# Gram-Schmidt rows repeated over the partitions through off-chip memory, in the expert stage of a four-layer kernel

## The diff under test

The row of each step is no longer made by a matmul. At the end of its body of a tile, SyncE waits until VectorE has updated `uvt`, stores all 64 vectors to off-chip memory (64 KB), waits until that has landed, and loads the two rows of the next step back, each repeated over 32 partitions, into a new tile `uv_row`. ScalarE's squared norm and VectorE's dot products and update read `uv_row` in SBUF where they read PSUM. ScalarE's square moves from behind Gelu slice 3 to behind slice 5, and VectorE's update moves behind the low part of the next tile's input (`a_xlo`). The copy that made `sel` is gone. Row 0 is fetched ahead of the loop. The scratch memory for dynamic DMA is set to 8192.

```diff
-    put("pick", ...)
+        uv_dram = nc.dram_tensor("uv_dram", (2, A_TILES + 1, D), F32, kind="Internal").ap()
-        sel = sb("sel", [2 * R, 2, R])
+        uv_row = sb("uv_row", [2 * R, D])
 # SyncE
+            def uv_rows(i):
+
+                sp.dma_start(uv_dram[:, 0:R, :], uvt[:, :]).then_inc(s["gs_out"], 16)
+                sp.wait_ge(s["gs_out"], apart(sp, i * 16 + 48))
+                for a in range(2):
+                    sp.dma_start(uv_row[a * R:(a + 1) * R, :],
+                                 uv_dram[a, bass.ds(i, 1), :].to_broadcast([R, D])).then_inc(s["gs_row"], 16)
+
             def a_tiles(e):
                 g0, g1 = bounds(sp, 0, e)
                 with sp.Fori(g0, g1) as g:
                     piece_in(g + 1)
                     a_store(g)
                     a_next(g + 1)
-
+                    sp.wait_ge(s["gs_step"], g + 1)
+                    uv_rows(g + 1)
+
+            sp.wait_ge(s["turned"], 4)
+            sp.wait_ge(s["gs_out"], 32)
+            sp.dma_start(uv_dram[:, 0:R, :], uvt[:, :]).then_inc(s["gs_out"], 16)
+            sp.wait_ge(s["gs_out"], 48)
+            for a in range(2):
+                sp.dma_start(uv_row[a * R:(a + 1) * R, :], uv_dram[a, 0:1, :].to_broadcast([R, D]))\
+                    .then_inc(s["gs_row"], 16)
 # TensorE
-                        if f == 3:
-                            pe.wait_ge(s["gs_sel"], apart(pe, g + 1))
-                            pe.matmul(ps[0:2 * R, 6, 0:D], sel[:, :, :], uvt[:, :], start=True, stop=True)\
-                                .then_inc(s["gs_row"], 1)
 # ScalarE
-                        if f == 3:
-                            act.wait_ge(s["gs_row"], g + 1)
-                            act.activation(ps[0:2 * R, 7, 0:D], ps[0:2 * R, 6, 0:D], ACT.Square,
+                        if f == 5:
+                            act.wait_ge(s["gs_row"], g * 32 + 32)
+                            act.activation(ps[0:2 * R, 7, 0:D], uv_row[:, :], ACT.Square,
                                            accum_out=gs[:, 0:1]).then_inc(s["gs_norm2"], 1)
 # VectorE
-            def gs_select(i):
-                dve.tensor_copy(sel[:, :, :], k("pick")[0:2 * R, :].rearrange("p (a j) -> p a j", a=2)
-                                [:, :, bass.ds(i, 1)].to_broadcast([2 * R, 2, R])).then_inc(s["gs_sel"], 1)
-
             def gs_dot(i):
-                dve.wait_ge(s["gs_norm2"], i + 1)
-                dve.tensor_tensor_reduce(junk, ps[0:2 * R, 6, 0:D], uvt, 1.0, 0.0, ALU.mult, ALU.add,
+                dve.wait_ge(s["gs_row"], i * 32 + 32)
+                dve.tensor_tensor_reduce(junk, uv_row[:, :], uvt, 1.0, 0.0, ALU.mult, ALU.add,
                                          gs[:, 1:2]).then_inc(s["gs_dot"], 1)
...
-                dve.scalar_tensor_tensor(uvt, ps[0:2 * R, 6, 0:D], gs[:, 6:7], uvt, ALU.mult, ALU.add)\
+                dve.scalar_tensor_tensor(uvt, uv_row[:, :], gs[:, 6:7], uvt, ALU.mult, ALU.add)\
                     .then_inc(s["gs_step"], 1)
...
             def a_tile(g):
-                dve.wait_ge(s["gs_step"], g)
-                gs_select(g)
                 finish("a", g, xb[:, :, :], 1e-12)
                 for j in range(FC // 2):
                     dve.wait_ge(s["a_gelu"], g * (FC // 2) + j + 1)
                     split_hidden(j, s["a_hi"], g * (FC // 2) + j + 1, s["a_split"])
                     if j == 2:
                         gs_dot(g)
+                a_xlo(g + 1)
                 gs_step(g)
-                a_xlo(g + 1)
 # set-up
-    nc = bacc.Bacc("TRN2", target_bir_lowering=False, num_devices=1)
+    nc = bacc.Bacc("TRN2", target_bir_lowering=False, num_devices=1, dynamic_dma_scratch_size=8192)
```

## What the kernel has to compute

```python
def _L0_cond_ref(...):                      # expert layer
    h = jax.nn.gelu(jnp.einsum('bsh,bhi->bsi', input_tensor, Wi_b) + bi_b[:, None, :], approximate=False)
    o = jnp.einsum('bsi,bih->bsh', h, Wo_b) + bo_b[:, None, :]
    r = o + input_tensor
    mu = jnp.mean(r, axis=-1, keepdims=True)
    var = jnp.mean(jnp.square(r - mu), axis=-1, keepdims=True)
    y = (r - mu) * jax.lax.rsqrt(var + LN_EPS)
    return y * g_b[:, None, :] + be_b[:, None, :]

def gram_schmidt(X):                        # X is U, then V: 256 x 32
    r = X.shape[1]
    Q = X
    for i in range(r):
        q = Q[:, i]
        q = q / (jnp.linalg.norm(q) + EPS)
        Q = Q.at[:, i].set(q)
        coeffs = q @ Q[:, i + 1:]
        Q = Q.at[:, i + 1:].add(-jnp.outer(q, coeffs))
    return Q
...
U_o = gram_schmidt(U)
V_o = gram_schmidt(V)
basis = U_o @ V_o.T
```

## Baseline

| | |
|---|---|
| measured time, median of 3 runs | 1987.28 us (1983.16 to 1991.57) |
| profiled execution, span | 1986.9 us |
| TensorE busy | 1643.5 us, 83% |
| VectorE busy | 1553.0 us, 78% |
| ScalarE busy | 887.9 us, 45% |
| GpSimd busy | 965.9 us, 49% |

### Profiler output for the unedited kernel

The page is one execution under the profiler, slowest core; times in us unless marked ns, Lnnn a source line. Parts: engine busy times, 40 slices in busy tenths (PEclk is TensorE's granted clock), DMA queues, the critical chain, the costliest instruction groups (busy, mean ns, idle before and its releaser), DMA issues.

```text
span 1986.9 us, 47644 instructions
## 1 busy us (share of the span) xinstructions
PE 1643.5 (83%) x15209; PEld 1524.9 (77%) x15210; DVE 1553.0 (78%) x2949; ACT 887.9 (45%) x1606; POOL 965.9 (49%) x863
## 2 busy tenths in 40 slices
PE   3999999999678989888888888898888885666764
PEld 2998898888568878888888888888888875566664
DVE  6888888888578888888888888888888874777553
ACT  2454555454244544444444545444444443543232
POOL 1555545555454454444535444544444432876344
PEclk9999999999779999999999999999999997888887
DMA  7222212221332222222222222222222301232111
GB/s 227 88 89 80 91 46 85 87 85 42 104 90 59 56 61 58 63 63 63 63 63 62 65 58 61 60 53 66 61 63 63 69 6 43 74 84 69 42 38 42
DMA packets 235426, 136.36 MB, mean 69 GB/s; under 512 B 155759, under 2 KB 223625, under 8 KB 234889
## 3 DMA queue, kind: packets, MB, share of 16 engines
q1 hardware_dynamic: 226153, 127.14, 23.9%
q10 hardware_dynamic: 9248, 8.92, 1.6%
HBM read 107.16 MB, written 28.84 MB: 68 GB/s over the span
## 4 chain that ended last, share of the span: by engine, by line
DVE 29%; PE 25%; issue 24%; POOL 15%; DMA 2%; DVEq 1%; ACT 1%; SPq 1%; POOLq 1%; ACTq 0%
PE ps L343 8%; POOL stage L1665 7%; PE ps L345 6%; PE ps L344 6%; DVE hid_h L1221 6%; DVE stage L1388 4%; DVE hid_l L1216 3%; POOL rstd L1586 3%; DVE shared L1378 3%; PE ps L725 2%; DVE amax L1393 2%; POOL xm L1672 2%; DVE stats L1229 2%; DVE shared L1351 1%; DVE xm L1351 1%
## 5 line engine op out<-in xcount | busy, mean ns | idle before, releaser
L1216 DVE TENSOR_TENSOR hid_l<-hid,hid_h 128x512 fp32r<-128x512 f32 x319 | 287.5, 901 | 10.9
L1586 POOL TENSOR_TENSOR rstd<-vare,minus_half 128x2 f32<-128x2 f32 x134 | 97.4, 727 | 369.4 <-DVE vare L1238 369.0
L343 PE MATMUL ps<-wc_hi,hid_h 128*128 128x256 f32 x676 | 208.6, 309 | 79.0 <-DVE hid_l L1216 79.0
L1686 POOL TENSOR_TENSOR stage<-stage,amax 128x1024 f32<-128x1024 f32 x64 | 125.3, 1957 | 286.8 <-DVE amax L1393 286.8
L1221 DVE CAST hid_h<-hid 128x512 fp32r<-128x512 f32 x319 | 173.1, 543 | 95.7 <-ACT hid L942 44.3
L343 PE MATMUL ps<-xh,wc_hi 128*128 128x256 f32 x720 | 219.2, 304 | 22.6 <-DVE wc_lo L1216 17.1
L343 PE MATMUL ps<-wb_hi,hid_h 128*128 128x256 f32 x512 | 169.8, 332 | 60.4 <-DVE hid_l L1216 60.4
L344 PE MATMUL ps<-xl,wc_hi 128*128 128x256 f32 x720 | 211.4, 294 | 0.0
L345 PE MATMUL ps<-xh,wc_lo 128*128 128x256 f32 x720 | 211.1, 293 | 0.0
L343 PEld LDWEIGHTS ps<-wc_hi,hid_h 128*128 128x128 f32 x676 | 138.2, 204 | 88.4 <-DVE hid_l L1216 88.2
L345 PE MATMUL ps<-wc_hi,hid_l 128*128 128x256 f32 x676 | 200.8, 297 | 0.0
(11 more groups left out here) (255 smaller groups left out, 5347.1 us busy)
## 6 DMA issues: line engine op xcount, KB each, us to landing
stage<-fside_Bx16xSxS SPq DMA_DIRECT2D x128, 256.0 KB, 3.9
ada<-emb_dram SPq DMA_DIRECT2D x128, 128.0 KB, 2.9
xin<-x SPq DMA_DIRECT2D x144, 64.0 KB, 2.1
l_out<-yout SPq DMA_DIRECT2D x35, 256.0 KB, 2.3
out<-stage SPq DMA_DIRECT2D x140, 64.0 KB, 1.9
stage<-l_out ACTq DMA_DIRECT2D x34, 256.0 KB, 2.7
stage<-L_cond_Wi SPq DMA_DIRECT2D x8, 1024.0 KB, 4.9
stage<-L_cond_Wo SPq DMA_DIRECT2D x8, 1024.0 KB, 7.2
```

Of the source, the lines that this page charges most:

```text
L343: pe.matmul(o, lhs[0], rhs[0], start=first, stop=False)
L1216: return dve.tensor_tensor(out_t, whole, high.bitcast(F32), ALU.subtract)
L1586: pool.tensor_tensor(to[:, :], of[:, :], minus_half[:, :], ALU.pow).then_inc(sem_rstd, 1)
L1686: pool.tensor_tensor(v, v, amax[:, p, :].rearrange("q (h o) -> q h o", o=1).to_broadcast([P, NH, S]), ALU.subtract).then_inc(s["b_sub"], 1)
```

## On the chip

Run time went up by 10.7%.

The changed kernel takes 2200.43 us (median; 2197.11 to 2205.89) against 1988.41 us before, measured beside it: 1.107 times as long, 95% interval 1.105 to 1.109, or 212 us more. The profiled execution's span is 2204.1 us, 217 us over that of before.

The account below looks back on a forecast made before the run. The prediction took a closed loop through SyncE's row fetch to bound the expert stage: 18.4 instead of 12.91 us a tile, 33 x 5.5 = 181 us more, the removed matmul hidden. It forecast 2165 us, range 2105 to 2230.

Parts of the forecast that it names:

- TensorE sets the pace before: Expert stage, kernel before: TensorE sets the pace, one tile starting 12.91 us after the other.
- The loop is closed, and ScalarE's and GpSimd's part plus SyncE's part up to the end of the input loads is 12.58 us: Expert tile: after a 0.7 us square, from the last two Gelus to the end of four input loads takes 12.58 us.
- VectorE can't make its last split without the row, and TensorE stalls behind it: Expert tile: VectorE can't reach its last split without the row, so TensorE stalls in its second layer; period 18.4 us.
- The store has landed after 2.1 us, as a 64 KB load does, and the waits between make up 0.3 us: SyncE's queue: the store of the 64 vectors lands in 2.1 us, like a 64 KB transfer; waits between add about 0.3 us.
- The sum: 18.4 us a tile, 33 x 5.5 = 181 us: Expert stage: 0.7 + 12.58 + 2.1 + 0.62 + 2.1 + 0.3 = 18.4 us instead of 12.91, adding 33 x 5.5 = 181 us.
- Changes of expert keep about their extra: Changes of expert, where weights are converted, should keep about the extra time they have in the kernel before.
- A lower TensorE clock behind the idle stretches could add some: Expert stage: a lower TensorE clock behind idle stretches could add some time; no size given.
- The removed matmul is worth 20 us but is hidden: Expert stage: removing the repeated row's matmul gives back about 34 x 0.6 = 20 us, hidden in the new idle time.
- strongest case for the other side: Register and input loads overlap the wait, rows arrive in time, TensorE stays the limit: 1967 us; chance of faster 0.05.

## Review

### Why the prediction was right, and where a term was off

**The main cause.** The changed kernel is 212 us slower because the row of each Gram-Schmidt step arrives at the end of a closed loop through SyncE, ScalarE and GpSimd. SyncE fetches it behind its other issues of the tile; those begin only when GpSimd has split its weight piece; GpSimd gets there only after ScalarE has normalised the tile; and ScalarE normalises only after the square, which waits for the row of the step before. One round took 19.03 us in ordinary tiles, where a tile took 12.91 us before. What shows it: with the same store and the same loads issued by ScalarE, outside that loop, the kernel took 1991.1 us instead of 2200.4; with everything issued by SyncE as in the change, but nobody waiting for the rows, 2011.5 us; and with the store and its landing taken out of the loop, the period fell by 3.4 us and the time by 108 us. All these kernels keep the other parts of the change (the square behind Gelu slice 5, the update behind the low part of the next input, the scratch memory for dynamic DMA), so the 212 us are not theirs.

The predicted steps one by one:

- *TensorE sets the pace before.* Right: 12.91 us a tile, granted clock 0.99 in 150 to 500 us, and hardly a wait of TensorE in an ordinary tile.
- *The loop is closed, and ScalarE's and GpSimd's part plus SyncE's part up to the end of the input loads is 12.58 us.* Right: 12.75 us in the changed kernel (256.93 to 269.68 us). The square in front of it took 0.42 us, not 0.7.
- *VectorE can't make its last split without the row, and TensorE stalls behind it.* Right: over 25 tiles VectorE waited 146.0 us for the row, and TensorE 116.2 us for splits, up to 4.9 us at a time.
- *The store has landed after 2.1 us, as a 64 KB load does, and the waits between make up 0.3 us.* This term was too small. From the store's issue to the row loads' issue it took 3.54 us. The issue itself takes 0.65 us, where the issue of a weight piece takes 0.35, and SyncE then waited another 2.6 us on average (64.5 us in 25 tiles). The trace of the kernel before held no such store followed by a wait; the time of a load was put in its place. The row loads came out a little shorter, 2.52 us for 2.72.
- *The sum: 18.4 us a tile, 33 x 5.5 = 181 us.* Added to the 1987 us of before this makes 2168 us; the forecast was put at 2165, 35 us under the 2200.4 measured. A tile took 19.03 us, 6.12 more than before, and 33 x 6.12 = 202 us. On top of its 6.12 us the first period adds 1.8 us (TensorE waits 5.0 us in it for input loads held up by the fetch of row 0), the seven changes of expert 0.33 us each, and start and end of the stage 4.0 and 3.2 us, which the sum had left out: together 213 us, as in the two profiles.
- *Changes of expert keep about their extra.* Right: 5.1 us before, 5.4 us after.
- *A lower TensorE clock behind the idle stretches could add some.* It came, but added nothing that can be seen. Over 150 to 650 us the granted clock was 0.84 on average. In a tile followed through, TensorE ran at the lower level of its clock, 1.2 GHz, for 4.6 us behind a stall of 4.65 us, and then at 2.4 GHz. Windows of the changed kernel (length, busy us of PE and PEld (x instructions), DVE, ACT, POOL, then the granted clock, DMA share, GB/s):

```profile
258.98:263.60 4.62, 4.62 (x21) 4.62 (x22) 4.07 (x9) 0.23 (x1) 3.95 (x5) 0.50 0.00 0
263.90:273.20 9.30, 9.30 (x78) 9.10 (x78) 3.65 (x10) 3.69 (x7) 1.31 (x3) 1.00 0.24 74
```

  At 0.50 its 21 matmuls started 0.21 us apart, against 0.12 us later, so it lost about 2 us a tile. It had finished all it could do at 273.5 us and waited 4.77 us for the next split at 278.26, so the loss lay in idle time; behind that stall the clock was 0.50 again. "TensorE: Matmul & The Clock Gate" of the Trainium skill (section "Part 1: The HAM clock gate") names the same two levels and calls the low one the default, from which activity releases the engine. The trace agrees, with 0.50 right behind the stall and 1.00 later.
- *The removed matmul is worth 20 us but is hidden.* The size is right: with constant rows and no transfers in the loop, the periods from the second on sum to 20.2 us less than before. That kernel also lacks VectorE's copy that fed the matmul and has the update moved; what each of these gave was not separated. But that kernel as a whole was only 9 us faster (1975.9 against 1984.7 us), because fetching row 0 ahead of the loop still cost 5.5 us in the first tile, and the stages behind took 4 us longer, unexplained. So the strongest case for the other side, that the rows arrive in time and TensorE stays the limit at 1967 us, was not reached even with rows that cost nothing in the loop.

What the prediction did not name is the second, smaller cost: SyncE's own time. With nobody waiting for a row, the transfers on SyncE still cost 36 us against none (2011.5 against 1975.9 us). Behind a change of expert SyncE, with the weight loads to issue too, came late with the input loads; in the tile followed through, TensorE stood 3.0 us and then had a granted clock of 0.72 over 6 us. In the changed kernel a change of expert adds hardly more than before (5.4 for 5.1 us), so there this lies within the longer wait for the row. The balance, each step a kernel that ran: -9 us with constant rows, no matmul and no transfers in the loop, +36 us with the transfers on SyncE, +189 us with the row's readers waiting for it; together 2200.4 - 1984.7 = 216 us, where the changed kernel, measured beside the kernel before, was 212 us slower. Issuing the transfers from ScalarE did not make them free either: that kernel took 1991.1 us, 15 us more than the one without them, so they ate up what the missing matmul gave.

"DMA: Bandwidth & Descriptors" of the Trainium skill (section "Issuing engines are not separate DMA queues") states that transfers of all issuing engines run on the same 16 DMA engines, and that starting them from several engines at once saves only the sequencer's time. The landing times fit the first half, without proving it: the row loads land in 1.8 us from SyncE and 1.9 us from ScalarE. But of the 209 us that the other engine saved here, 189 go already when SyncE still issues everything and nobody waits for a row. That part was no issue time; it came from the place in the order.

### What to carry to other kernels

Before moving a value onto a DMA, walk the issuing engine's stream: everything ahead of the issue, and everything those instructions wait for, becomes a condition of the value. If one of them waits, however indirectly, for a consumer of the value before, the whole way round is the period, and it is summed from the rows of a single tile. Latency that is hidden is cheap, if not free: once they were issued where the tile had time to spare, the same store and reload left the kernel within 0.4% of before, 15 us above the kernel without them.

### What the runs showed that was not expected

- From the issue of a 64 KB store from 64 partitions to off-chip memory to the next issue, behind a wait for its landing, SyncE took 3.54 us (0.65 us for the issue, 2.6 us of waiting). A load of a 1 KB row repeated over 32 partitions landed in 1.8 us.
- A stall of TensorE costs more than its length where nothing else is waited for: behind 3.0 us without work at a change of expert the granted clock of a 6 us stretch was 0.72, and that tile took 16.7 us instead of 12.0. Behind a 4.65 us stall of the changed kernel it was 0.50 for 4.6 us, but there the loss fell into idle time.
- With the round trip on ScalarE's queue, the stores of the finished tiles landed in 3.7 us (median) instead of 2.3 us, and TensorE waited 12.8 us for input loads in 350 us, where it had waited 1.3.
